# Node rows of the products by the bases laid out so that each SBUF-to-SBUF transfer reads every eighth partition

### Which function is being tuned?

```python
def _L3_gnn_ref(h, src, dst, rel_type, norm, bases, w_comp):
    weight = jnp.einsum('rb,bio->rio', w_comp, bases)
    xw = jnp.einsum('ni,rio->nro', h, weight)
    msg = xw[src, rel_type] * norm
    out = jax.ops.segment_sum(msg, dst, num_segments=h.shape[0])
    return jax.nn.relu(out)
...
x = _layernorm(x + _L3_gnn_ref(x, src, dst, edge_type_32, edge_weight1, L3_gnn_bases, L3_gnn_w_comp), axis=-1)
```

### Which lines change?

The columns of the transposed and split node tile are written in another order: node 16q + n of a tile goes to column 8n + q. The products of the multiplication thus lie on partition 8n + q of `by_base`, and transfer q reads partitions q, q + 8, ..., q + 120 in place of 16q to 16q + 15. What each transfer writes, and where, is as before, and so are its bytes. The two VectorE operations that write `t_hi` and `t_lo` write with a stride of 8 elements.

```diff
                         for q in range(P // 16):
                             sp.dma_start(rows[:, i % 2, q * D:(q + 1) * D],
-                                         by_base[q * 16:(q + 1) * 16, i % 2, :].rearrange("n (b c) -> n b c", c=D)).then_inc(rows_in[i % 2], 16)
+                                         by_base[q:P:8, i % 2, :].rearrange("n (b c) -> n b c", c=D)).then_inc(rows_in[i % 2], 16)
...
                         dve.wait_ge(halves_masked, i + 1)
-                        nc.vector.tensor_copy(t_hi[:, i % 2, :], t_masked[:, :])
-                        nc.vector.tensor_tensor(t_lo[:, i % 2, :], tp, t_masked[:, :], ALU.subtract).then_inc(halved, 1)
+
+                        apart = lambda a: a.rearrange("p (k n q) -> p k q n", k=2, q=8)
+                        in_order = lambda a: a.rearrange("p (k q n) -> p k q n", k=2, q=8)
+                        nc.vector.tensor_copy(apart(t_hi[:, i % 2, :]), in_order(t_masked[:, :]))
+                        nc.vector.tensor_tensor(apart(t_lo[:, i % 2, :]), in_order(tp), in_order(t_masked[:, :]), ALU.subtract).then_inc(halved, 1)
```

### What did one profiled run look like?

One profiled execution on the slowest core, in us unless ns is written; L12 is line 12 of the kernel. 1 busy time (PEld: TensorE's weight loads), 2 busy tenths in 40 slices (PEclk: granted clock), 3 DMA queues, 4 the chain that ended last, 5 costly groups with the idle time before them and its releaser, 6 DMA issues. The chain is left out here.

```text
span 5483.6 us, 61236 instructions
## 1 busy us (share of the span) xinstructions
PE 3985.6 (73%) x17200; PEld 2940.3 (54%) x17200; DVE 2205.7 (40%) x5193; ACT 2489.6 (45%) x5161; POOL 1633.1 (30%) x1722
## 2 busy tenths in 40 slices
PE   0118877788799996999988999577777556555553
PEld 0106655566588874777766888444444344334432
DVE  8840111111333333433344211366565544444446
ACT  0024544456566664555546666255555422222221
POOL 1077777773000000000000000100000177777773
PEclk9999998899899998999999999788888777777786
DMA  9522332333655548999966455299999833333333
GB/s 393 240 79 81 112 95 74 100 96 94 190 149 150 153 136 208 225 222 226 226 170 177 143 145 141 74 320 326 324 325 319 279 104 103 104 102 102 104 103 98
DMA packets 849912, 933.69 MB, mean 170 GB/s; under 512 B 395130, under 2 KB 788514, under 8 KB 817907
## 3 DMA queue, kind: packets, MB, share of 16 engines
q1 hardware_dynamic: 691100, 708.67, 43.4%
q0 software_dynamic: 68640, 118.18, 7.9%
q10 hardware_dynamic: 89907, 103.65, 5.9%
HBM read 404.56 MB, written 395.56 MB: 146 GB/s over the span
## 5 line engine op out<-in xcount | busy, mean ns | idle before, releaser
L1855 POOL DMA_INDIRECT work<-rel_table,idx_rel x832 | 804.0, 966 | 1080.3 <-PEq L1861 827.2
L1869 PE MATMUL psum<-work,onehot 128*128 128x256 f32 x1664 | 608.6, 530 | 462.0 <-DMA work<-rel_table,idx_rel 299.9
L190 POOL DMA_INDIRECT count_t<-count_col,at_t x783 | 764.4, 976 | 247.1 <-issue 247.1
L1869 PEld LDWEIGHTS psum<-work,onehot 128*128 128x128 f32 x1664 | 418.5, 263 | 652.4 <-DVE work L1894 543.3
L1199 PE MATMUL psum<-hl_gcn,values_gcn 128*128 128x512 f32 x2450 | 638.5, 410 | 73.3 <-ACT values_gcn L1113 57.3
L787 PE MATMUL psum<-hl_first,values_first 128*128 128x512 f32 x2450 | 681.7, 401 | 0.0
L1845 ACT ACTIVATE onehot<-onehot,weight 128x128 f32<-128x128 f32 x832 | 265.5, 389 | 796.0 <-DVE onehot L1882 796.0
L1199 PE MATMUL psum<-hl_sage,values_sage 128*128 128x512 f32 x2450 | 587.3, 397 | 36.4 <-ACT values_sage L1113 22.9
L1199 PE MATMUL psum<-hl_mean,values_mean 128*128 128x512 f32 x2450 | 560.9, 391 | 24.3 <-ACT values_mean L1113 22.9
L1894 DVE TENSOR_TENSOR work<-work,psum 128x256 f32 x832 | 350.7, 422 | 562.1 <-PE psum L1869 461.1
L1199 PEld LDWEIGHTS psum<-hl_gcn,values_gcn 128*128 128x128 f32 x2450 | 454.1, 191 | 212.3 <-ACT values_gcn L1113 73.6
(11 more groups left out here) (296 smaller groups left out, 4710.1 us busy)
## 6 DMA issues: line engine op xcount, KB each, us to landing
rel_table<-bases_raw SPq DMA_DIRECT2D x131, 1024.0 KB, 6.4
count_t<-state SPq DMA_DIRECT2D x50, 1568.0 KB, 28.1
chunk_sage<-count_t SPq DMA_DIRECT2D x225, 320.0 KB, 3.2
count_c<-chunk_gcn ACTq DMA_DIRECT2D x225, 320.0 KB, 3.5
chunk_mean<-count_c SPq DMA_DIRECT2D x225, 320.0 KB, 3.0
state<-count_t SPq DMA_DIRECT2D x275, 256.0 KB, 3.2
rel_table<-stage SPq DMA_DIRECT2D x65, 1024.0 KB
rows<-by_base SPq DMA_DIRECT2D x392, 128.0 KB
```

The source lines that it names most:

```text
L190: pool.indirect_dma_start(count_t_flat, bass.IndirectOffsetOnAxis(at_t[:, col:col + 1], 0), count_col[:, col:col + 1], None).then_inc(scat ...
L1855: pool.indirect_dma_start(gathered[:, q % RING * GROUP + k, :], None, rows_dram, bass.IndirectOffsetOnAxis(idx_rel[:, pair:pair + 1], 0))\
L1869: ins = nc.tensor.matmul(products[:, slot, :], onehot[:, slot, :], gathered[:, g * GROUP + k, :], start=True, stop=True)
```

### How fast was the old version?

| | |
|---|---|
| time, median of 3 | 5503.99 us (5503.42 to 5506.63) |
| profiled execution: time, span | 5485.41 us, 5483.6 us |
| PE busy | 3985.6 us (73%) |
| DVE busy | 2205.7 us (40%) |
| ACT busy | 2489.6 us (45%) |
| POOL busy | 1633.1 us (30%) |
| SP's DMA queue q1 | 708.67 MB, 43.4% of 16 engines' span |
| rows<-by_base | 392 transfers of 128 KB |

### Did it help?

Change in run time: -1.0%.

The kernel takes 5447.72 us (median of 4 runs, 5439.28 to 5450.82) against 5505.07 us (4 runs of the kernel before): a ratio of 0.9897, 95% interval 0.9884 to 0.9909. That is 57 us less, a gain outside the uncertainty, about half of the forecast 108 us. The profiled execution of the kernel before took 5485.41 us, less than any of its timed runs, and that of the changed kernel 5450.82 us, so between the two profiles lie only 35 us.

The account below looks back on a forecast made before the run. The prediction took the DMA engines to bound the stage that builds rel_table, about 16.1 us a tile. Saving 2.2 us in each of 49 tiles, 108 us, from 5505.07 us gave 5396 us, range 5325 to 5490.

Parts of the forecast that it names:

- forecast 108 us: Stage that builds rel_table: 49 tiles times 2.2 us saved, the predicted total gain.
- the copies are its slow phase: Table stage: copies within SBUF fill some 6.3 us a tile near 190 GB/s, beside stores near 420 GB/s.
- source partitions, not small packets: Copies within SBUF: rival blamed small packets and SP's issue, nothing saved, near 5516 us; chance of slower 0.06.
- saving of 2.2 us a tile: Copies within SBUF in the table stage: spread source partitions shorten each of 49 tiles by this much.
- bound of 3.8 us: Copies of a tile: most that can be saved if they ran at 420 GB/s in 2.5 us; 186 us in all.
- Over half: Share of the 3.8 us a tile taken as saved, 2.2 us, since SP's issue and PE's work stay.
- second floor: SP's issue of eight copies, at least 607 ns each, 4.9 us a tile, hides only behind stores already queued.
- comes close: Table stage: PE's 12 us a tile with its waits nears the tile time and limits the saving.
- the strided writes cost almost nothing: Two DVE operations, 295 and 418 ns a tile: doubled, 35 us on an engine 39% idle, almost none counts.

### Why was the prediction right in its direction and twice too large in its size?

**Main cause.** The stage that builds the table is bound by the DMA engines, and how long they take for a copy within SBUF depends on which partitions the copy reads. When all eight copies of a tile read the same 16 neighbouring partitions, a packet of 1 KB took 147 ns in the mean and the kernel 5746 us. Reading every eighth partition makes packets faster: 68.5 ns in the mean in place of 83.9. Over 1024 packets a tile on 16 engines that is 0.99 us, and the tile got 1.03 us shorter (16.19 to 15.16 us), 50 us in 49 tiles, of the 57 us (ratio 0.9897, interval 0.9884 to 0.9909) that the kernel gained. With the new copies alone, VectorE's writes left plain, the kernel took the same 5448.6 us.

The reading behind it is crowding: several of the 16 engines read from one group of partitions at a time. The traces show packet times, not engines or groups, but the times come at several levels (about 46, 72 to 100 and 140 to 174 ns), and the grouping of partitions into ports that is named below puts the runs in the right order.

**That the DMA engines limit the stage, and the copies are its slow phase: right.** Their share is 0.96 to 0.97 before and after. The rates of the stores did not change; only the low phases got shorter. Their size was read a little wrong: a phase lasts 7.2 us, not 6.3, and its 190 GB/s hold about 0.4 MB of stores beside the 1.05 MB of the copies.

**That source partitions, not small packets, make the phase slow: right.** All of the change's gain comes without a byte, packet or issue less. By the Trainium skill, page "SBUF — State Buffer", section "Door 1: The DMA port swizzle", 16 neighbouring partitions reach 4 of the 16 ports and 16 at a step of 8 reach 8. The runs agree: at a step of 2 within 32 partitions, which by that rule reach 8 ports too, the kernel took 5448.3 us, as at a step of 8 (mean packets of 72.6 and 68.5 ns). When all copies read partitions 0 to 15 they ran at 92 GB/s, where the page has 104 GB/s measured for them.

**The saving of 2.2 us a tile: twice too large; it measured 1.03.** The prediction took somewhat over half of a bound of 3.8 us, which is the time of the copies less what they would take at the 420 GB/s of the stores. The bound was fair: with four copies of 256 KB that read 32 partitions at a step of 4 a tile took 12.86 us, 3.3 us less than before. "Over half" passed over two things, and both were in view:

- The crowding is eased, not ended. With a step of 8 half of the packets take 72 to 100 ns, beside 46 to 48 uncrowded. With eight copies that read 32 partitions at a step of 4 the mean fell to 48 ns, the tile to 14.40 us and the kernel to 5408 us. So 31 to 40 of the 51 us that are missing from the forecast stay in the crowding (31 if each kernel is compared with the kernel before on its own chip).
- SP's issues are a second floor. The prediction named it (eight issues of at least 607 ns, 4.9 us), but a saving of 2.2 us needs the copies done in 4.1 us of its 6.3, so it counted on hiding the floor behind queued stores. The issues hide only in part, and they last longer than the sum says: SP takes 8.8 us for the eight copies of a tile before the change, 8.5 us after it and 7.9 us with eight copies at a step of 4. The first four, given while stores still run, mostly take 1.2 to 1.4 us each; the last four, 0.6 us each once packets are fast, fall in the phase of the copies. With eight copies at a step of 4 the engines were busy 0.75 of that phase. With four copies of 256 KB from the same partitions the kernel took 5343 us, 65 us less. Packets of 2 KB alone, with eight issues, changed nothing (5418 against 5417 us, at a step of 7).

Before the change the crowding was milder than in one copy alone: half of the packets took under 50 ns. This fits engines that have run ahead into the next copy and read other partitions there. With that taken away, by reading the same 16 each time, the tile grew from 16.19 to 21.39 us.

**That TensorE "comes close": wrong.** The prediction gave TensorE's 12 us a tile as a second reason for a small saving. In the run with tiles of 12.86 us it was busy 79% of the stage and the DMA share was 1.00. Its busy time is not fixed: 12.2 us a tile at a mean granted clock of 0.83 before the change, 10.2 us there, at 0.97.

**That the strided writes cost almost nothing: right.** They take 0.39 us a tile more, 19 us in all, and alone they made a ratio of 0.9994 (0.9984 to 1.0004).

**What stays open.** How much of the 65 us is SP's own time per issue, and how much what follows an issue before the first packet, was not told apart. Nor was anything tried on why the first copies of a tile take SP twice as long as the last ones.

### What carries over to other kernels?

Where many small copies within SBUF show a low rate at a full DMA share, look at the time of one packet: several levels (here about 46, 72 to 100 and 140 to 174 ns for 1 KB) point to engines that meet on source partitions, and a different step between them can help without a byte less. Before sizing the gain, ask whether the new step ends the crowding or only eases it: here easing it gave 57 us, and ending it with as many issues 88 to 97. Then look at the issues, and at each of them by its place in the queue, not at their median alone: fewer and larger copies were worth as much again (65 us beside 57) once the sources were spread.

### What did the runs show of the hardware that was not expected?

- Steps of 2 (within 32 partitions) and of 8 (over all 128) are equally good, 15.26 and 15.16 us a tile; 32 sources at a step of 4 don't crowd at all (a packet of 2 KB takes 86 ns in the mean, one of 1 KB 48 ns), while a step of 3 does (115.5 ns).
- An issue of a copy of 128 KB within SBUF takes SP 0.60 us for the last four of a tile, whether it makes 128 packets or 64; the first four, given while stores run, take 1.2 to 1.4 us. A store of 1 MB to DRAM takes at least 0.32 us.
- VectorE's writes of 4-byte values cost nothing extra at a stride of 2 (295 and 418 ns) and half as much again at a stride of 8 (432 and 675 ns).
